# Output stores issued by ACT, chunks of the narrow block stored without gaps, and ACT's copy of a chunk made in two halves

## The edit

- The store of the output tile `res` is issued by ACT, at position 8 of the next block, instead of by SP in its list of loads; ACT's loads of the next rows follow it at position 8 instead of 7.
- `raw`, `a_hi`, `a_lo` and `acc` are laid out flat, and a chunk's tiles stand side by side at the width of the block. For full blocks nothing moves; for the last block (272 rows) a load, copy or sum is one contiguous piece per partition instead of four pieces of 272 in rows of 512.
- ACT's copy of a split chunk is two instructions, one for tiles 0 and 1 and one for the rest, each with its own increment. TensorE waits for the first and does the matmuls of its two tiles (for both products of a chunk that has two), then for the second. VectorE waits for both.

```diff
@@ -35,6 +35,7 @@
         self.cols = min(R, N - b * R)
         self.rows = rows_of(k)
         self.tiles = len(self.rows)
+        self.width = self.tiles * self.cols
         self.items = p == 1
         self.second = p == 2 or k < min(b, EARLY)
 
@@ -154,10 +155,10 @@
     feat_at = (nc.sbuf_base + 31) // 32 * 32
     feat = sb("feat", [128, SLOTS, C, F], f32r)
     feat_f32 = nc.alloc_sbuf_tensor_at("feat_f32", [128, SLOTS, C, F], f32, offset=feat_at)
-    raw = sb("raw", [128, RAW, C, R])
-    a_hi = sb("a_hi", [128, SPLIT, C, R], f32r)
-    a_lo = sb("a_lo", [128, SPLIT, C, R], f32r)
-    acc = sb("acc", [128, C, R])
+    raw = sb("raw", [128, RAW, C * R])
+    a_hi = sb("a_hi", [128, SPLIT, C * R], f32r)
+    a_lo = sb("a_lo", [128, SPLIT, C * R], f32r)
+    acc = sb("acc", [128, C * R])
     s_t = sb("s_t", [128, R])
     x_in = sb("x_in", [128, C * F + C])
     h0_t = sb("h0_t", [128, R])
@@ -231,8 +232,7 @@
                     if old.p == 1:
                         sp.wait_ge(summed, old.g + 1)
                 src = adj[st.b, st.k] if st.b < NB - 1 else adj_last[st.k]
-                sp.dma_start(raw[:, st.slot, 0:st.tiles, 0:st.cols], src[:, 0:st.tiles]).then_inc(
-                    raw_loaded[st.slot], 16)
+                sp.dma_start(raw[:, st.slot, 0:st.width], src[:, 0:st.width]).then_inc(raw_loaded[st.slot], 16)
 
             def load_item(k):
                 sp.dma_start(feat_f32[:, ITEM_LO[k]], items[k]).then_inc(item_loaded[k], 16)
@@ -241,10 +241,6 @@
                 sp.wait_ge(h2_stored, 16 * (k - EARLY + 1))
                 sp.wait_ge(chunk_used, step_at(1, NB - 1, OLD_ITEM[k]).g + 1)
                 sp.dma_start(feat_f32[:, H2_LO[k]], h2_dram[k]).then_inc(h2_loaded[k - EARLY], 16)
-
-            def store_out(n):
-                sp.wait_ge(res_ready, n + 1)
-                sp.dma_start(out[n], res[:]).then_inc(out_stored, 16)
 
             for st in STEPS:
                 if st.turn == 0:
@@ -252,9 +248,6 @@
                 load_chunk(st)
                 if st.turn == NB and EARLY <= st.pos + 8 < NB - 1:
                     load_h2(st.pos + 8)
-                if st.turn > NB and st.pos == 8:
-                    store_out(st.b - 1)
-            store_out(NB - 1)
             sp.wait_ge(x1_stored, 16 * NB)
             sp.wait_ge(h2_stored, 16 * (NB - 1 - EARLY))
             sp.wait_ge(part_stored, 16 * (NB - 1))
@@ -279,9 +272,10 @@
                 if st.s >= SPLIT:
                     act.wait_ge(a_hi_used, st.s - SPLIT + 1)
                     act.wait_ge(a_lo_ready, st.s - SPLIT + 1)
-                here = (slice(0, P), slice(0, st.tiles), slice(0, st.cols))
-                nc.scalar.activation(a_hi[:, st.s % SPLIT][here], raw[:, st.slot][here], ACT.Copy).then_inc(
-                    a_hi_ready, 1)
+                middle = 2 * st.cols
+                for low, high in ((0, middle), (middle, st.width)):
+                    nc.scalar.activation(a_hi[:, st.s % SPLIT, low:high], raw[:, st.slot, low:high],
+                                         ACT.Copy).then_inc(a_hi_ready, 1)
 
             def convert(c):
                 if c.p == 1:
@@ -366,6 +360,10 @@
                     act.wait_ge(part_stored, 16 * (NB - 1))
                     act.dma_start(part[:, 0:cols], part_dram[b, :, 0:cols]).then_inc(part_loaded, 16)
 
+            def store_out(n):
+                act.wait_ge(res_ready, n + 1)
+                act.dma_start(out[n], res[:]).then_inc(out_stored, 16)
+
             def first_s(pos):
 
                 if pos == 1:
@@ -386,8 +384,11 @@
                     norms(st.turn, st.pos, st.p == 1, st.turn > 0)
                 if st.turn == 0 and st.pos == 3:
                     load_constants()
-                if st.p == 2 and st.pos == (st.length - 3 if st.b == 0 else 7):
+                if st.turn > NB and st.pos == 8:
+                    store_out(st.b - 1)
+                if st.p == 2 and st.pos == (st.length - 3 if st.b == 0 else 8):
                     load_rows(st.b)
+            store_out(NB - 1)
 
 
         @block.vector
@@ -408,16 +409,16 @@
                                         ALU.subtract).then_inc(feat_lo_ready, 1)
 
             def split_chunk(st):
-                dve.wait_ge(a_hi_ready, st.s + 1)
+                dve.wait_ge(a_hi_ready, 2 * st.s + 2)
                 if st.s >= SPLIT:
                     dve.wait_ge(chunk_used, split_steps[st.s - SPLIT].g + 1)
-                here = (slice(0, P), slice(0, st.tiles), slice(0, st.cols))
-                nc.vector.tensor_tensor(a_lo[:, st.s % SPLIT][here], raw[:, st.slot][here],
-                                        a_hi[:, st.s % SPLIT][here].bitcast(f32), ALU.subtract).then_inc(a_lo_ready, 1)
+                nc.vector.tensor_tensor(a_lo[:, st.s % SPLIT, 0:st.width], raw[:, st.slot, 0:st.width],
+                                        a_hi[:, st.s % SPLIT, 0:st.width].bitcast(f32),
+                                        ALU.subtract).then_inc(a_lo_ready, 1)
 
             def sum_chunk(st):
 
-                here = (slice(0, P), slice(0, st.tiles), slice(0, st.cols))
+                here, n = acc[:, 0:st.width], st.cols
                 if st.pos == 0:
                     return
                 dve.wait_ge(raw_loaded[st.slot], 16 * st.loads)
@@ -426,18 +427,18 @@
                     dve.wait_ge(raw_loaded[first.slot], 16 * first.loads)
                     if st.b:
                         dve.wait_ge(rows_summed, st.b)
-                    nc.vector.tensor_tensor(acc[here], raw[:, first.slot][here], raw[:, st.slot][here],
+                    nc.vector.tensor_tensor(here, raw[:, first.slot, 0:st.width], raw[:, st.slot, 0:st.width],
                                             ALU.add).then_inc(summed, 2)
                     return
                 dve.wait_ge(summed, st.g)
-                nc.vector.tensor_tensor(acc[here], acc[here], raw[:, st.slot][here], ALU.add).then_inc(summed, 1)
+                nc.vector.tensor_tensor(here, here, raw[:, st.slot, 0:st.width], ALU.add).then_inc(summed, 1)
                 if st.pos == NB - 1:
                     dve.wait_ge(summed, st.g + 1)
-                    nc.vector.tensor_tensor(acc[:, 0:2, 0:st.cols], acc[:, 0:2, 0:st.cols], acc[:, 2:4, 0:st.cols],
+                    nc.vector.tensor_tensor(acc[:, 0:2 * n], acc[:, 0:2 * n], acc[:, 2 * n:4 * n],
                                             ALU.add).then_inc(folded, 1)
                     dve.wait_ge(folded, st.b + 1)
                     dve.wait_ge(h0_turned, st.b + 1)
-                    nc.vector.tensor_tensor(total[:, 0:st.cols], acc[:, 0, 0:st.cols], acc[:, 1, 0:st.cols],
+                    nc.vector.tensor_tensor(total[:, 0:n], acc[:, 0:n], acc[:, n:2 * n],
                                             ALU.add).then_inc(rows_summed, 1)
 
             def norms(turn, pos, user, tail):
@@ -572,23 +573,24 @@
                     pe.wait_ge(raw_loaded[st.slot], 16 * st.loads)
                     for out_, lo, hi, opens, closes in made:
                         for t, rows in enumerate(st.rows):
-                            last = nc.tensor.matmul(out_, feat_f32[0:rows, lo, t], raw[0:rows, st.slot, t, 0:n],
+                            last = nc.tensor.matmul(out_, feat_f32[0:rows, lo, t], raw[0:rows, st.slot, t * n:t * n + n],
                                                     start=opens and t == 0, stop=closes and t == st.tiles - 1)
                     last.then_inc(chunk_used, 1)
                     return
                 high, low = a_hi[:, st.s % SPLIT], a_lo[:, st.s % SPLIT]
-                pe.wait_ge(a_hi_ready, st.s + 1)
-                for out_, lo, hi, opens, closes in made:
-                    for t, rows in enumerate(st.rows):
-                        nc.tensor.matmul(out_, feat[0:rows, lo, t], high[0:rows, t, 0:n],
-                                         start=opens and t == 0, stop=False)
-                        last = nc.tensor.matmul(out_, feat[0:rows, hi, t], high[0:rows, t, 0:n],
-                                                start=False, stop=False)
+                for half in range(2):
+                    pe.wait_ge(a_hi_ready, 2 * st.s + half + 1)
+                    for out_, lo, hi, opens, closes in made:
+                        for t, rows in list(enumerate(st.rows))[2 * half:2 * half + 2]:
+                            nc.tensor.matmul(out_, feat[0:rows, lo, t], high[0:rows, t * n:t * n + n],
+                                             start=opens and t == 0, stop=False)
+                            last = nc.tensor.matmul(out_, feat[0:rows, hi, t], high[0:rows, t * n:t * n + n],
+                                                    start=False, stop=False)
                 last.then_inc(a_hi_used, 1)
                 pe.wait_ge(a_lo_ready, st.s + 1)
                 for out_, lo, hi, opens, closes in made:
                     for t, rows in enumerate(st.rows):
```

(4 more changed lines are left out.)

## The program it belongs to

```python
h = maximum(layernorm(x), 0)
x = x + relu(adj @ (item_feat @ W_item.T + b_item) + (h @ W_user.T + b_user))
h = maximum(layernorm(x), 0)
d = rowsum(adj) ** -0.5              # 0 where the row sum is 0
x = x + ((d[:, None] * adj * d[None, :]) @ h) @ W.T + b
```

## The kernel as it stood

| what | value |
|---|---|
| time before, median of 3 runs | 2457.42 us (2453.17 to 2457.46) |
| profiled execution: its time, its span | 2455.93 us, 2454.1 us |
| TensorE (PE) busy | 2382.1 us, 97% |
| VectorE (DVE) busy | 2111.5 us, 86% |
| ScalarE (ACT) busy | 1038.8 us, 42% |
| PE's idle time until ACT's `a_hi`, whole span | 50.6 us in 23 waits |
| PE's idle time until DVE's `a_lo`, whole span | 10.2 us in 13 waits |
| PE's idle time until a chunk load, whole span | 6.1 us in 1 wait |
| from one full split chunk's first matmul to the next one's, undisturbed (2142.61 to 2145.33 us) | 2.72 us |
| loads of full chunks after 1790 us, median from issue to landing | 8.1 us |
| chain that ended last: PE, DMA, DVE, ACT | 85%, 7%, 4%, 2% |

### Profiler output for the unedited kernel

The page is one execution under the profiler, slowest core; times in us unless marked ns, Lnnn a source line. Parts: engine busy times, 40 slices in busy tenths (PEclk is TensorE's granted clock), DMA queues, the critical chain, the costliest instruction groups (busy, mean ns, idle before and its releaser), DMA issues.

```text
span 2454.1 us, 24607 instructions
## 1 busy us (share of the span) xinstructions
PE 2382.1 (97%) x9544; PEld 1723.1 (70%) x9544; DVE 2111.5 (86%) x1719; ACT 1038.8 (42%) x847; POOL 0.7 (0%) x7
## 2 busy tenths in 40 slices
PE   8999999999999999999999999999998999999998
PEld 4556666666777777777777777787777777767677
DVE  7999999999999989989988988988877777777776
ACT  2232333333334334323323333347665665655554
POOL 0000000000000000000000000000000000000000
PEclk9999999999999999999999999999999999989899
DMA  9878777776667666666667666679889988887886
GB/s 396 324 293 300 297 276 276 271 268 266 248 249 266 232 240 254 237 234 247 244 242 264 238 232 250 215 270 367 365 323 360 354 356 324 339 347 313 331 323 255
DMA packets 129029, 704.58 MB, mean 287 GB/s; under 512 B 13072, under 2 KB 29200, under 8 KB 53776
## 3 DMA queue, kind: packets, MB, share of 16 engines
q1 hardware_dynamic: 112640, 674.72, 71.5%
q10 hardware_dynamic: 16272, 28.29, 3.4%
HBM read 685.21 MB, written 17.74 MB: 286 GB/s over the span
## 4 chain that ended last, share of the span: by engine, by line
PE 85%; DMA 7%; DVE 4%; ACT 2%; issue 2%; SPq 0%; DVEq 0%; ACTq 0%
PE s_ps L575 21%; PE s_ps L583 16%; PE s_ps L591 15%; PE s_ps L585 15%; DMA raw<-adj 6%; PE part_ps L583 5%; PE part_ps L585 5%; PE part_ps L591 5%; ACT a_hi L283 2%; DVE a_lo L415 1%; DVE acc L433 1%; DVE res L526 1%; DMA feat_f<-items 1%; PE nat L628 1%; PE nat L610 1%
## 5 line engine op out<-in xcount | busy, mean ns | idle before, releaser
L415 DVE TENSOR_TENSOR a_lo<-raw,a_hi 128x2048 fp32r<-128x2048 f32 (+2 forms) x491 | 1078.5, 2198 | 301.5 <-ACT a_hi L283 298.1
L283 ACT ACTIVATE a_hi<-raw 128x2048 fp32r<-128x2048 f32 (+2 forms) x491 | 902.2, 1841 | 944.7 <-DMA raw<-adj 282.3
L583 PE MATMUL s_ps<-a_hi,feat 128*128 128x512 f32 (+2 forms) x1924 | 807.6, 421 | 50.9 <-ACT a_hi L283 50.6
L433 DVE TENSOR_TENSOR acc<-acc,raw 128x2048 f32<-128x2048 f32 (+1 forms) x360 | 794.7, 2208 | 11.4 <-DVE acc L433 0.5
L585 PE MATMUL s_ps<-a_hi,feat 128*128 128x512 f32 (+2 forms) x1924 | 752.2, 392 | 0.0
L575 PE MATMUL s_ps<-raw,feat_f 128*128 128x512 f32 (+1 forms) x1312 | 576.5, 587 | 6.1 <-DMA raw<-adj 6.1
L591 PE MATMUL s_ps<-a_lo,feat 128*128 128x512 f32 (+2 forms) x1924 | 532.7, 396 | 10.7 <-DVE a_lo L415 10.2
L583 PEld LDWEIGHTS s_ps<-a_hi,feat 128*128 128x128 f32 (+1 forms) x1924 | 368.7, 192 | 173.5 <-ACT a_hi L283 59.7
L591 PEld LDWEIGHTS s_ps<-a_lo,feat 128*128 128x128 f32 (+1 forms) x1924 | 357.2, 191 | 120.2 <-DVE a_lo L415 26.8
L575 PEld LDWEIGHTS s_ps<-raw,feat_f 128*128 128x128 f32 x1312 | 248.1, 190 | 263.4 <-issue 253.7
L585 PEld LDWEIGHTS s_ps<-a_hi,feat 128*128 128x128 f32 (+1 forms) x1924 | 369.4, 192 | 89.3 <-issue 23.4
(11 more groups left out here) (56 smaller groups left out, 572.2 us busy)
## 6 DMA issues: line engine op xcount, KB each, us to landing
raw<-adj SPq DMA_DIRECT2D x587, 1024.0 KB, 6.8
raw<-adj SPq DMA_DIRECT2D x38, 768.0 KB, 6.1
raw<-adj_last SPq DMA_DIRECT2D x28, 544.0 KB, 4.6
x_and_d<-x1d ACTq DMA_DIRECT2D x20, 258.0 KB, 5.0
x_in<-x_and_d ACTq DMA_DIRECT2D x20, 258.0 KB, 3.4
feat_f<-items SPq DMA_DIRECT2D x20, 256.0 KB, 9.7
x_in<-xs ACTq DMA_DIRECT2D x20, 256.0 KB, 2.9
out<-res SPq DMA_DIRECT2D x20, 256.0 KB, 3.2
```

The lines of the kernel that those rows point to most:

```text
L283: nc.scalar.activation(a_hi[:, st.s % SPLIT][here], raw[:, st.slot][here], ACT.Copy).then_inc(a_hi_ready, 1)
L415: nc.vector.tensor_tensor(a_lo[:, st.s % SPLIT][here], raw[:, st.slot][here], a_hi[:, st.s % SPLIT][here].bitcast(f32), ALU.subtract).then ...
L433: nc.vector.tensor_tensor(acc[here], acc[here], raw[:, st.slot][here], ALU.add).then_inc(summed, 1)
L583: nc.tensor.matmul(out_, feat[0:rows, lo, t], high[0:rows, t, 0:n], start=opens and t == 0, stop=False)
```

## Forecast, written ahead of the run

The prediction took TensorE's second-pass stops behind SP's store, and the lower clock after them, as the loss, with the DMA near its limit. 82 - 13 - 4 + 1 = 66 us gain gave 2391 us, range 2371 to 2424.

## Measured

Faster: a run takes 3.5% less time than it did.

The kernel after takes 2370.11 us (median of four runs, 2367.98 to 2372.32), the kernel before 2456.68 us (four runs, 2453.17 to 2457.46): a ratio of 0.965, 95% interval 0.9634 to 0.9667. The gain is 86.6 us.

A forecast was written before the change was run, and what follows sets the result against it.

The forecast's parts named there:

- The cause and the direction: Second pass: SP waits to store the output tile, holding back chunk loads; 19 TensorE waits, 46.3 us; faster had chance 0.94.
- The lower clock as a second price of a stop: Second pass: granted clock of 0.96 and 0.93 over the 270 and 360 us windows costs 36 us beyond idle time.
- ceiling: Second pass: most the change could gain, 46 us of TensorE waits plus 36 us of clock, 82 us.
- 13 us taken back for a DMA at its limit: Late second-pass blocks ask 405 GB/s where the DMA gave 411; short stops remain, 0.7 us a block, 13 us.
- 4 us charged for the halved copy: Halving ACT's copy repeats its fixed part, about 0.2 us a chunk; 4 us charged in the first pass.
- 1 us for the gapless narrow block: The gapless narrow chunks were to gain 1 us.
- The chance of 0.03 for slower: 0.2 us a chunk reaches TensorE through VectorE in first pass (47 us), DMA keeps stops: about 2500 us, chance 0.03.

## Looking back

### Why the prediction found the cause and took back too much

The main cause of the measured outcome: in the second pass SP reached the output store of a block before VectorE had written the tile, and stood there 178.3 us in 19 waits with the next chunk loads behind it. After 18 of the 19 TensorE ran out of chunks; its idle time after 1740 us was 47.4 us and the lower clock behind the stops cost 40.1 us more. In the kernel after these are 0.9 and 0.5 us, and the time went from 2456.68 to 2370.11 us.

- **The cause and the direction: right, and shown.** With the store moved to ACT alone the kernel took 2364.28 us, where the kernel before took 2442.97 on that chip. With everything else of the change but the store put back it took 2447.44 us. With the store left to SP, on its own queue, but four loads later, it took 2368.27 against 2441.12 us. It is the place in an in-order list that counted, not the engine. The Trainium skill (DMA: Bandwidth & Descriptors, Issuing engines are not separate DMA queues) says that DMAs issued by different engines share the same 16 DMA engines and gain only issue time; by that rule no bandwidth was to be had from moving the store, and the run with the store still on SP agrees, within 5 us of the one that moved it. The prediction also said that ACT would find the tile written; it was, by 0.1 us.
- **The lower clock as a second price of a stop: right, a little small.** The prediction took 36 us from clocks of 0.96 and 0.93 over long windows; windows of 2 us add up to 40.1 us. It also left out the last 54 us of the span, in which 3.1 us of this lie. Together with the idle time its ceiling was 82 us, and 86.1 us were there.
- **13 us taken back for a DMA at its limit: wrong, and the step that failed.** The prediction divided a late block's 11.0 MB by 27.2 us and got a demand of 405 GB/s, beside 411 seen, and charged 0.7 us of short stops a block. But a late block (ten chunks) takes TensorE 28.27 us, as the kernel after shows over and over (2164.20 to 2192.46 us): its nine full chunks are 9 x 2.72 = 24.5 us of that, and the chunk with the 16-row tile and the block's end work take 3.8 us, where the prediction had put in 2.7. That is 11.0 / 28.27 = 389 GB/s, and stretches of 3 us had moved 426 and 429. In the profiled execution of the kernel after the DMA ran at a share of 0.96 to 0.99, TensorE stood 0.9 us in the whole second pass, and none of it for `a_hi`. With one whole copy per chunk in place of the halves, which were to soften such stops, there was no wait for `a_hi` after 1740 us either.
- **What a loaded DMA did cost, in other runs.** Not the chunks came late but the load of `part`, the stored partial sum of the block. With the store alone moved, the profiled execution took 2374.68 us, 10 us more than the other three of that kernel, with `part` late in six blocks and TensorE idle for 6.1 us behind VectorE. With two more row loads per block, a demand of 408 GB/s, five late blocks were 12.35 us longer together and the kernel took 2384.74 us (the kernel after, measured apart, 2370.11). So a price of the size that was charged appeared at the demand that was reckoned with, 405 to 408 GB/s, and not at 389; that run also put more issues on ACT, so this fits and is no proof.
- **4 us charged for the halved copy: not found in the time.** The estimate was 0.2 us a chunk, from single copies. Back to back, the two halves take 2.01 us where one copy takes 1.92, so 0.09 us. VectorE's waits for `a_hi` before 1740 us were 124.2 us with halves and 126.0 without, and with one copy per chunk the kernel, measured apart, took 2374.46 us (2364.38 to 2376.99), no less than with two. The Trainium skill (ScalarE: Activation LUTs, What ACT_TABLE_LOAD costs) says that back-to-back ACTIVATEs overlap by about 93 ns. The trace agrees: one half takes 1.05 us by the mean, and 2 x 1.05 - 2.01 = 0.09 us.
- **1 us for the gapless narrow block: not resolved.** Loads of 544 KB land in 4.0 us instead of 4.6 (median), but only the last block has them, and the kernel without that layout, with the stores moved, was not slower on its chip (2364.28 us).

The sum was 82 - 13 - 4 + 1 = 66 us. With nothing taken back and the clock at its true size it would have been 86, which is what was measured. The 21 us by which the forecast of 2391 us was too high are the 13 and the 4 us, which did not appear, and 4 us of clock. The chance of 0.03 for slower rested on the halved copy reaching TensorE through VectorE in the first pass while the stops stayed; in the kernel after neither happened.

### What to carry to other kernels

An issuing engine's list is a queue with a head: a store that waits for a result must stand behind the loads that do not need it, wherever it is issued; look for a row in which the loading engine itself waits for a compute engine's result. Price a stop of TensorE at its idle time plus the clock that follows, and read that clock from short windows behind a stop. Before taking a gain back for a limit, divide the bytes by the time the bound engine really needs for a whole block, end work and odd tiles included; a few per cent decide whether the limit bites. Near the limit, look at every load and not only at the large ones: here the chunks had five buffers to fall back on, and a row load of 256 KB that is needed at a fixed moment came late first.

### What the runs showed of the hardware beyond the expected

- Behind a stop of 3.42 us the granted clock fell to 0.50 and came back at 1.00 within ten microseconds, with PE busy throughout; that cost 3.4 us. Another stop of 3.42 us cost 1.7 us of clock, one of 2.25 us cost 3.4 and one of 1.25 us nothing, so the price does not follow the length of the stop. In the second pass the clock loss was 40.1 us behind 19 stops, 30.7 us with the store put back into the kernel after, and 0.0 to 2.4 us in the five kernels without them.
- A kernel with such stops scatters more: the kernel before ran from 2434.24 to 2456.34 us on one chip, with a mean clock of 0.993 in the fastest run and 0.983 in the slowest, and 0.010 x 2445 = 24 us is about the 22 between them. The kernel with SP's store four loads later stayed within 2367.4 to 2368.95 us. Kernels in which the load of `part` came late scatter too, without much loss of clock: 2373.5 to 2387.01 us with two more row loads.
- A DMA issue on ACT is not always cheap, and it was dearer where three stood in a row. With the output store in front of the two row loads, the issue of `part` took 0.35 to 1.97 us in the kernel after (17 issues from 1790 us on, median 0.53), 0.46 to 2.03 us with the store alone moved (median 0.92) and 0.47 to 2.50 us with two more row loads (median 0.73). With the two row loads alone it took 0.45 us all 17 times in the kernel before, and 0.44 to 0.57 us with one of 1.53 in the kernel with SP's store four loads later, where the DMA's share was 0.97 to 0.99 as well. So a full DMA alone does not make it long. The place of the loads differs too (position 8 against 7), and why some take long and others not stays open.
- Nor did a long issue by itself cost time: in the kernel after one took 1.97 us, and TensorE did not wait. The late blocks that got longer in the other runs are those in which `part` landed 12.0 us or more after its issue.
